# Attention steps in two rounds with one ring of seven PSUM banks

**Profiler page.** One profiled execution on the slowest core, in us unless ns is written; L12 is line 12 of the kernel. 1 busy time (PEld: TensorE's weight loads), 2 busy tenths in 40 slices (PEclk: granted clock), 3 DMA queues, 4 the chain that ended last, 5 costly groups with the idle time before them and its releaser, 6 DMA issues. The chain is left out here.

```text
span 2797.3 us, 57578 instructions
## 1 busy us (share of the span) xinstructions
PE 2637.2 (94%) x22246; PEld 2159.7 (77%) x22246; DVE 1856.4 (66%) x5001; ACT 1317.1 (47%) x2447; POOL 694.7 (25%) x478
## 2 busy tenths in 40 slices
PE   5999599999999999999999999999799999999998
PEld 4888477777777777777777777777578988988887
DVE  6888587787787777787777787777551451531712
ACT  2000255556556555555555556555443343343432
POOL 3666624134124224124224124220000000000000
PEclk9999799999999999999999999999899999999999
DMA  4667502212212212212212212211244544544544
GB/s 139 205 206 215 198 30 72 73 48 79 72 43 82 69 41 80 80 33 82 71 40 79 72 42 80 69 43 34 96 158 163 199 151 150 182 166 151 186 144 151
DMA packets 143893, 298.76 MB, mean 107 GB/s; under 512 B 20100, under 2 KB 63108, under 8 KB 135688
## 3 DMA queue, kind: packets, MB, share of 16 engines
q1 hardware_dynamic: 129608, 274.42, 28.6%
q10 hardware_dynamic: 14016, 20.62, 2.7%
HBM read 198.50 MB, written 96.47 MB: 105 GB/s over the span
## 5 line engine op out<-in xcount | busy, mean ns | idle before, releaser
L694 ACT ACTIVATE long_pt<-ps_t 128x512 f32<-128x512 f32 (+3 forms) x576 | 298.4, 543 | 590.6 <-PE ps_t L837 589.6
L837 PE MATMUL ps_t<-ident,long_rows 128*128 128x128 f32 x3200 | 419.7, 279 | 4.1 <-DVE long_pt L774 0.7
L678 ACT ACTIVATE long_rows<-long_rows,row_min 128x1152 f32<-128x1152 f32 (+7 forms) x256 | 416.0, 1639 | 8.6 <-DVE row_min L741 8.6
L858 PE MATMUL ps_v<-long_pt,v 128*64 128x128 f32 x6400 | 412.1, 279 | 0.0
L858 PEld LDWEIGHTS ps_v<-long_pt,v 128*64 128x64 f32 x6400 | 350.5, 139 | 77.2 <-issue 68.4
L741 DVE CUSTOM_DVE_ANT_0 long_rows<-ps_s,bias,row_min 128x512 f32<-128x512 f32 (+3 forms) x640 | 398.0, 667 | 16.8 <-PE ps_s L819 16.3
L837 PEld LDWEIGHTS ps_t<-ident,long_rows 128*128 128x128 f32 x3200 | 342.1, 140 | 66.0 <-issue 42.5
L651 POOL CAST piece_hi<-piece 128x512 fp32r<-128x512 f32 x48 | 29.3, 611 | 1119.1 <-DVE lo_max L781 717.0
L819 PE MATMUL ps_s<-k_hi,q_hi 64*128 64x512 f32 (+2 forms) x1280 | 279.1, 432 | 28.7 <-DVE k_lo L726 27.8
L774 DVE COPY long_pt<-ps_t 128x512 f32<-128x512 f32 (+2 forms) x320 | 207.3, 650 | 101.2 <-PE ps_t L837 99.1
L819 PE MATMUL ps_s<-k_hi,q_lo 64*128 64x512 f32 (+2 forms) x1280 | 239.4, 369 | 0.0
(11 more groups left out here) (124 smaller groups left out, 5019.9 us busy)
## 6 DMA issues: line engine op xcount, KB each, us to landing
slab_hi<-slab_scratch SPq DMA_DIRECT2D x100, 512.0 KB, 3.7
slab_lo<-slab_scratch SPq DMA_DIRECT2D x100, 512.0 KB, 4.5
qk_scratch<-turned_qk SPq DMA_DIRECT2D x256, 64.0 KB, 2.2
qk_scratch<-turned_qk ACTq DMA_DIRECT2D x256, 64.0 KB, 2.4
v_scratch<-v_rows SPq DMA_DIRECT2D x16, 1024.0 KB, 4.7
v<-v_scratch SPq DMA_DIRECT2D x16, 1024.0 KB, 6.2
attn_scratch<-o_turned SPq DMA_DIRECT2D x256, 64.0 KB, 1.5
hb_lo<-attn_scratch SPq DMA_DIRECT2D x16, 1024.0 KB, 10.3
```

The lines of the kernel that those rows point to most:

```text
L678: act.activation(r, r, ACT.Exp, bias=row_min[:, t, head, last:last + 1], scale=-1.0, accum_out=row_sum[:, t, head:head + 1]).then_inc(expe ...
L694: act.activation(pt[kind][:, head, k0:k0 + k, :], ps_t[:, bank(e), 0:k * P].rearrange("p (k c) -> p k c", k=k), ACT.Copy).then_inc(out_by_ ...
L837: last = pe.transpose(ps_t[:, bank(e), j * P:(j + 1) * P], rows_of(step, kind)[:, head, (k0 + j) * P:(k0 + j + 1) * P], ident[:])
L858: last = pe.matmul(ps_v[d, kind, :], v[:, n % 2, k, d], pt[kind][:, head, k, :], start=k == 0, stop=k == t)
```

**Timings so far.**

| what | value |
|---|---|
| median of 3 runs | 2806.57 us (2803.96 to 2812.51) |
| the profiled execution: its own time, and its span | 2799.09 us, 2797.3 us |
| busy, share of the span: TensorE matmul, weight load | 94%, 77% |
| busy, share of the span: VectorE, ScalarE, GpSimd | 66%, 47%, 25% |
| mean granted TensorE clock | 0.981 |
| first and last start of a score matmul | 329.1 us, 1992.3 us |
| 1000 to 1400 us, busy: matmul, weight load, VectorE, ScalarE | 385.87, 308.82, 311.62, 231.60 us |

**Computes.**

```python
# x: (2, 2048, 256), 16 heads of 64
q, k, v = split(x @ w_qkv + b_qkv)           # rotary on q and k
scores = einsum('bhqd,bhkd->bhqk', q, k) / sqrt(192)
scores = scores + rel * slopes * 8.0         # rel = min(k_pos - q_pos, 0)
weights = softmax(where(causal, scores, -1e9))
attn = einsum('bhqk,bhkd->bqhd', weights, v)
x = layernorm(x + einsum('bshd,hdm->bsm', attn, w_out) + b_out)
x = layernorm(x + ffn(x))                    # silu-gated, two gelu layers
```

**Patch.** A step has two rounds instead of three: round 0 holds the first two score units and the first eight key tiles of the long tile, round 1 the rest of the long tile and the whole short tile. Scores and turned blocks take banks in turn from one ring of seven, in the order in which TensorE fills them; one step takes 21 places. The inverses of both tiles are made, turned, copied and applied together, once at the end of a step. ScalarE's order becomes: exponentials of the long tile, copies of round 0, exponentials of the short tile, copies of round 1, the inverse. The copies of turned blocks are shared out anew: VectorE has four a step, ScalarE six, besides the inverse. The stores of both tiles leave together (not shown).

```diff
-RING = 3
+RING = 7
...
-ROUNDS = 3
+ROUNDS = 2
 STEP_UNITS = 5
-CUT_GROUPS = 2
+CUT_UNITS = CUT_GROUPS = 2
 def round_units(step, r):
-    n_long = len(score_units(query_tile(step, 0)))
-    assert n_long + len(score_units(query_tile(step, 1))) == STEP_UNITS
-    units = [(0, c, c) for c in range(n_long)] + [(1, c, n_long + c) for c in range(STEP_UNITS - n_long)]
-    cuts = (0, 2, n_long, STEP_UNITS)
-    return [(kind, c, STEP_UNITS * step + i) for kind, c, i in units[cuts[r]:cuts[r + 1]]]
+    units = [(kind, c) for kind in range(2) for c in range(len(score_units(query_tile(step, kind))))]
+    assert len(units) == STEP_UNITS
+    return [(kind, c, STEP_UNITS * step + i) for i, (kind, c) in enumerate(units) if (i >= CUT_UNITS) == (r == 1)]
...
@@ -88,30 +80,40 @@
 def round_groups(step, r):
-    kind = 1 if r == 2 else 0
-    groups = range(len(turn_groups(query_tile(step, kind))))
-    if kind == 0:
-        groups = [g for g in groups if (g >= CUT_GROUPS) == (r == 1)]
-    return [(step, kind, h, g) for h in range(2) for g in groups] + ([(step, kind, 2, 0)] if r else [])
-ENTRIES = [e for _s in range(ALL_STEPS) for _r in range(ROUNDS) for e in round_groups(_s, _r)]
+    groups = [(step, kind, h, g) for kind in range(2) for h in range(2)
+              for g in range(len(turn_groups(query_tile(step, kind))))]
+    return [e for e in groups if (e[1] == 1 or e[3] >= CUT_GROUPS) == (r == 1)]
+ENTRIES = []
+for _s in range(-1, ALL_STEPS):
+    for _r in range(ROUNDS):
+        if _s + 1 < ALL_STEPS:
+            ENTRIES += [("s", u, h) for _, _, u in round_units(_s + 1, _r) for h in range(2)]
+        if _s >= 0:
+            ENTRIES += round_groups(_s, _r)
+            if _r == ROUNDS - 1:
+                ENTRIES.append(("i", _s))
 PLACE = {e: i for i, e in enumerate(ENTRIES)}
...
 def by_act(e):
-    _, kind, h, g = e
-    if h == 2:
+    if e[0] == "i":
         return True
-    if kind:
-        return h == 1 and g == 1
-    return g % 2 == 0 or (g == 3 and h == 1)
-ACT_SUM = list(itertools.accumulate((by_act(e) for e in ENTRIES), initial=0))
-DVE_SUM = list(itertools.accumulate((not by_act(e) for e in ENTRIES), initial=0))
+    step, kind, h, g = e
+    if kind == 0 and g < CUT_GROUPS:
+        return h == 1
+    return round_groups(step, 1).index(e) not in (1, 3)
...
-        inv_rows = sb("inv_rows", [P, 2, 2, DH])
-        inv_wide = sb("inv_wide", [P, 2, 2, P])
-        o_turned = sb("o_turned", [P, 4, P])
+        inv_rows = sb("inv_rows", [P, 2, 2 * DH])
+        inv_wide = sb("inv_wide", [P, 2, P])
+        o_turned = sb("o_turned", [P, 2, 2, P])
...
         row_min = sb("row_min", [P, NT, 2, NT // 4])
-        row_sum = sb("row_sum", [P, NT, 2])
+        row_sum = sb("row_sum", [P, 2, 2])
...
-        ps_s = ctx.enter_context(nc.psum_tensor("ps_s", [P, 2, 2, BANK], F32))
-        ps_t = ctx.enter_context(nc.psum_tensor("ps_t", [P, RING, BANK], F32))
+        ps = ctx.enter_context(nc.psum_tensor("ps_ring", [P, RING, BANK], F32))
         ps_v = ctx.enter_context(nc.psum_tensor("ps_v", [P, 2, P], F32))
...
+        def ring_wait(eng, e):
+            if PLACE[e] >= RING:
+                held = ENTRIES[PLACE[e] - RING]
+                if held[0] == "s":
+                    _, unit, head = held
+                    eng.wait_ge(biased, 2 * unit + head + 1)
+                else:
+                    wait_copied(eng, held)
...
             def exp(step, kind):
                 t = query_tile(step, kind)
+                if steps(step - 1):
+                    act.wait_ge(inverted, step)
                 units = STEP_UNITS * step + (STEP_UNITS if kind else len(score_units(t)))
                 last = len(score_units(t)) - 1
                 for head in range(2):
                     act.wait_ge(biased, 2 * units - 1 + head)
                     r = rows_of(step, kind)[:, head, 0:width(t)]
                     act.activation(r, r, ACT.Exp, bias=row_min[:, t, head, last:last + 1], scale=-1.0,
-                                   accum_out=row_sum[:, t, head:head + 1]).then_inc(exped, 1)
+                                   accum_out=row_sum[:, kind, head:head + 1]).then_inc(exped, 1)
             def evacuate(step, r):
                 for e in round_groups(step, r):
                     if by_act(e):
                         _, kind, head, g = e
-                        act.wait_ge(turned, PLACE[e] + 1)
-                        if head == 2:
-                            if step >= 2:
-                                act.wait_ge(normed, tiles_done(step - 2, kind))
-                            act.activation(inv_wide[:, kind, step % 2, :], ps_t[:, bank(e), 0:P], ACT.Copy) \
-                                .then_inc(out_by_act, 1)
-                        else:
-                            k0, k = turn_groups(query_tile(step, kind))[g]
-                            act.activation(pt[kind][:, head, k0:k0 + k, :],
-                                           ps_t[:, bank(e), 0:k * P].rearrange("p (k c) -> p k c", k=k),
-                                           ACT.Copy).then_inc(out_by_act, 1)
+                        k0, k = turn_groups(query_tile(step, kind))[g]
+                        act.wait_ge(turned, TURN_PLACE[e] + 1)
+                        act.activation(pt[kind][:, head, k0:k0 + k, :],
+                                       ps[:, bank(e), 0:k * P].rearrange("p (k c) -> p k c", k=k),
+                                       ACT.Copy).then_inc(out_by_act, 1)
+            def copy_inverse(step):
+                e = ("i", step)
+                act.wait_ge(turned, TURN_PLACE[e] + 1)
+                if steps(step - 1):
+                    act.wait_ge(normed, step)
+                act.activation(inv_wide[:], ps[:, bank(e), 0:2 * P].rearrange("p (a c) -> p a c", a=2), ACT.Copy) \
+                    .then_inc(out_by_act, 1)
             for i, (lo, hi) in enumerate(FIRST_RANGES):
                 act.wait_ge(first_loaded[i], 32)
                 act.activation(q_hi[:, 0, lo:hi], q_lo[:, 0, lo:hi].bitcast(F32), ACT.Copy)
                 act.activation(k_hi[:, 0, lo:hi], k_lo[:, 0, lo:hi].bitcast(F32), ACT.Copy).then_inc(first_high, 1)
-            for step in range(-1, ALL_STEPS):
-                if steps(step):
-                    exp(step, 1)
-                    evacuate(step, 0)
-                    evacuate(step, 1)
-                if steps(step + 1):
-                    exp(step + 1, 0)
-                if steps(step):
-                    evacuate(step, 2)
+            for step in range(ALL_STEPS):
+                exp(step, 0)
+                evacuate(step, 0)
+                exp(step, 1)
+                evacuate(step, 1)
+                copy_inverse(step)
...
-            def invert(step, kind):
-                t = query_tile(step, kind)
-                dve.wait_ge(exped, exps(step, kind, 1))
-                dve.reciprocal(row_inv[:, kind, :], row_sum[:, t, :]).then_inc(inverted, 1)
+            def invert(step):
+                dve.wait_ge(exped, exps(step, 1, 1))
+                dve.reciprocal(row_inv[:], row_sum[:]).then_inc(inverted, 1)
                 if steps(step - 1):
-                    dve.wait_ge(turned, PLACE[step - 1, kind, 2, 0] + 1)
-                dve.wait_ge(inverted, tiles_done(step, kind))
-                dve.tensor_copy(inv_rows[:, kind, :, :],
-                                row_inv[:, kind, :].rearrange("p (h a) -> p h a", a=1).to_broadcast([P, 2, DH])) \
+                    dve.wait_ge(turned, TURN_PLACE["i", step - 1] + 1)
+                dve.wait_ge(inverted, step + 1)
+                dve.tensor_copy(inv_rows[:].rearrange("p k (h d) -> p k h d", h=2),
+                                row_inv[:].rearrange("p k (h a) -> p k h a", a=1).to_broadcast([P, 2, 2, DH])) \
                     .then_inc(inv_spread, 1)
...
-            def norm(step, kind):
-                i = tiles_done(step, kind) - 1
-                dve.wait_ge(pv_done, i + 1)
-                wait_evacuated(dve, (step, kind, 2, 0))
-                if i >= 4:
-                    dve.wait_ge(stored[i % 4], i // 4 * 16)
-                dve.tensor_tensor(o_turned[:, i % 4, :], ps_v[:, kind, :], inv_wide[:, kind, step % 2, :], ALU.mult) \
-                    .then_inc(normed, 1)
...
+            def norm(step):
+                dve.wait_ge(pv_done, step + 1)
+                wait_copied(dve, ("i", step))
+                if step >= 2:
+                    dve.wait_ge(stored[step % 2], step // 2 * 32)
+                dve.tensor_tensor(o_turned[:, step % 2, :, :], ps_v[:], inv_wide[:], ALU.mult).then_inc(normed, 1)
...
+            def evacuate(step, r, i):
+                e = [e for e in round_groups(step, r) if not by_act(e)][i]
+                _, kind, head, g = e
+                k0, k = turn_groups(query_tile(step, kind))[g]
+                dve.wait_ge(turned, TURN_PLACE[e] + 1)
+                dve.tensor_copy(pt[kind][:, head, k0:k0 + k, :],
```

(158 more changed lines are left out.)

**Forecast.** TensorE was taken to bound attention. From 2806.6 us, 79 us of switches and 45 us of waits go and 20 us of new waits come: 2703 us, range 2660 to 2765 us.

**Effect.** The kernel now needs 5.4% less time.

| | before | after |
|---|---|---|
| median | 2806.34 us (4 runs) | 2656.72 us (4 runs, 2654.16 to 2657.86) |
| ratio to before, with 95% interval | | 0.946, 0.9446 to 0.9475 |
| span of the profiled execution | 2797.3 us | 2656.1 us |
| first to last weight load of attention | 329.1 to 2008.2 us, 1679.1 us | 329.0 to 1865.6 us, 1536.5 us |
| the rest of the span | 1118.2 us | 1119.5 us |

A forecast was written before the change was run, and what follows sets the result against it.

The forecast's parts named there:

- waits for banks and for the inverse: TensorE in attention: waits for a copied block or inverse total 0.70 us a step, 90 us; about half, 45 us, goes.
- new waits: Turning of the second head waits for ScalarE's long-tile exponentials, up to half a us in the widest steps; 20 us added.
- The bound: TensorE bounds the attention stage, busy 12.37 of 12.40 us in one step; VectorE had 9.85, ScalarE 7.02.
- The switches between scoring, weighing and turning: TensorE in attention: idle time at these switches and inverses falls by 0.61 us a step, 79 us in all.
- 4 of 11 switches: Per attention step, nine switches and two inverses become six switches and one pair of inverses, so 4 of 11 go.
- 168 us: Idle time before TensorE's weight loads put down to issue, 600 to 1900 us: 1.69 us a step.
- 19.2 us: TensorE's matmul idle time before the inverse, 600 to 1900 us, counted among the waits of 0.70 us a step.
- feared wait behind VectorE: At a step's end the inverse waits 0.1 to 0.4 us behind VectorE's bias, scaling and one block copy.
- The strongest way to slower: TensorE stands one whole long exponential per attention step, 1.85 us x 128 = 237 us: about 2920 us; slower had chance 0.08.

**Why the prediction was right in direction and mechanism, and sized the waits too small.**

The kernel went from 2806 to 2657 us; forecast were 2703 us, with 2660 as the lower end. The direction and the mechanism were right. The step that failed is the size of the waits: the prediction let only half of TensorE's 90 us of waits for banks and for the inverse go, 45 us, and about 70 us went. It also set new waits at 20 us where about 10 us came, and it had no term for the clock, which gave some 14 us.

**The bound.** TensorE was forecast to bound attention, so that all that is gained is what it no longer waits or switches. It holds: TensorE's matmuls were busy for 385.9 of the 400 us from 1000 to 1400 us before and for 396.9 us after. The profiled executions differ by 141 us, attention by 142.5 us, and the rest of the span is the same within 1.3 us.

**The switches between scoring, weighing and turning: 79 us forecast, about 67 us measured, and 14 us of the clock.** The forecast was the idle time ahead of weight loads that the profile puts down to issue, 1.69 us a step, times 4 of 11 switches. Measured from the start of one weight load to the start of the next, the intervals at switches lost 80.6 us net, that is, after taking off what scoring, weighing and turning grew by because work moved into them. About 14 us of this is no switch. In the kernel before, TensorE's granted clock fell in attention nine times from 2.4 to 1.2 GHz for 3.4 us, each time shortly after TensorE had stood 1.6 us for the inverse of the row sums; in the kernel after it did not fall in the steps. The prediction had no term for this. That 79 lies close to 80.6 is thus partly luck. So is the way to it: of its 168 us, 21.7 us (12 stands of 1.81 us ahead of the inverse's weight load) are the same stands as the 19.2 us that it counted once more as a wait for the inverse. Without them, three of nine switches of 1.47 us a step make 63 us, near to the 67 us. Issue is no pure count of switches after the change either: it fell to 1.46 us a step, not to the 1.08 us that the forecast implies. Putting the third round back with the shared ring kept costs 97 us, of which 18 us are the clock's again.

**Waits for banks and for the inverse: 45 us forecast, about 70 us measured.** The forecast took half of 90 us, because the inverse would wait 0.1 to 0.4 us a step behind VectorE. (It says that seven banks return the blocks' banks later than they are needed; its sum counts the opposite, and the opposite came.) All waits of turned blocks for a copy went: turning takes 47.5 us less, net of the new waits of the next paragraph, so about 56 us gross, and its line, with 72.3+14.5+2.8 us of idle time before copies, has none now. The inverse takes 13.6 us less. The feared wait behind VectorE is there in 40 of 128 steps, 12.9 us in all, the lowest end of what 0.1 to 0.4 us a step would make, and less than the 24.0 us of the kernel before.

**New waits for the exponentials: 20 us forecast, about 10 us measured.** The list of TensorE's waits has only two, 1.6 us, both in the last step of all, where no scoring of a next step comes first. But the profile books others under issue. In the kernel after, in the widest step of 2048 keys:

```profile
...
1374.68 1.99 ACT L690 ACTIVATE long_rows<-long_rows,row_min 128x2048 f32<-128x2048 f32 x1
1375.79 0.85 PEld L840 LDWEIGHTS ps_ring<-ident,long_rows 128*128 128x128 f32 x8 [0.17 <-issue]
...
1376.87 0.86 PEld L840 LDWEIGHTS ps_ring<-ident,long_rows 128*128 128x128 f32 x8 [0.23 <-issue]
...
```

The first head's eight blocks are turned from 1375.79 us on, at 0.109 us a block; the second head's exponential ends at 1376.67 us, and only at 1376.87 us does its first block start. From the start of the first of these sixteen blocks to that of the last, turning takes 1.69 to 1.70 us in most steps, 1.79 us in the 16 with 1792 keys and 1.90 to 1.92 us in 30 of the widest. With the last step that is about 10 us. So the forecast of a wait in the widest steps was right in kind, about 0.2 us and not up to half a us.

**The strongest way to slower,** TensorE standing for a whole exponential in each step, did not happen, for the same reason: outside the last step the wait is about 0.2 us at most. The danger lay elsewhere and was not seen. Two rounds put three score units in a row, and with four banks for scores the third waits for the bias of the first. With two rounds and the old banks, four for scores and three for turned blocks, the kernel took 2847.6 us, 41 us more than before. The prediction counted the shared ring only among the waits of turned blocks, and did not look at the score units, which need it most.

**Main cause.** TensorE does the same work with about 142 us less of switches, waits and slow clock. One round less saves about 67 to 78 us of switches, and with these banks this is to be had because scores and turned blocks share them in the order of use: with two rounds, putting back the fixed split of four and three costs 191 us, 143 us of it in scoring and 50 us in turning. It is not the number of banks: a shared ring of six took 2657.0 us, as seven did, and one of five 2728.3 us, still 119 us less than seven banks split into four and three. Six serve because the third score unit then takes the places of two turned blocks that are copied by then; with five it waits for the bias of the first head of the first unit. Other fixed splits were not tried. What the merged inverse is worth alone was not tried either; with three rounds and the old banks it left the kernel 12 us slower than before, with the copies and VectorE's order changed too. That the shorter stands for the inverse kept the clock up is argued from the traces: with three rounds and the shared ring TensorE stood 2.04 us ahead of the inverse in 15 steps, and the clock fell after 13 of them; with two rounds and the old banks it stood at most 1.3 us, more often, and the clock did not fall in the steps.
